# A rearranged first gather, narrower block columns, biases folded into the expert weights, and earlier, whole sums on GpSimd

### What does this kernel compute?

```python
xn = layernorm(x)                                  # x: 4 x 2048 x 256
# attention: a scan over 2048 steps of each batch row, H = 128
Q, K, V = xn @ Wq.T + bq, xn @ Wk.T + bk, xn @ Wv.T + bv
u = k / (norm(k) + EPS);  Au = A @ u;  denom = 1 + u . Au
A = A - outer(Au, Au) / denom;  M = M + outer(v, (k . q) * Au / denom);  o = M @ q
attn = O @ Wo.T + bo
# experts: top 2 of 8, gates normalised over the two
y_e = xn @ We[e].T + be[e]
out = x + attn + sum over the two chosen e of gate_e * y_e
```

### Which lines change?

The factored blocks of both halves of a chunk now stand in the same columns: ScalarE copies the first half's block beside the second's, one gather product takes both halves, VectorE takes them out with two copies, and panels, updates and trailing subtractions cover 160 columns where they covered 224. The mean-free x makes its first column redundant, so row 0 of each expert's weights is subtracted from all rows, x's first column is set to 1 in the rows that are sent, and row 0 holds the expert's bias plus the output bias; gates, their transposes and the fourth product of the projection go. In the last stage, x has five buffers and both x and the first expert output are loaded earlier; GpSimd sums each group in one instruction, three groups between the two blocks of pairs. VectorE's adds come in another order, the last group is added and stored in halves, and the second set of block transposes comes two pairs later.

```diff
-    Y_AFTER = 24
+    Y_AFTER = (24, 26)
     V_AFTER = SLOTS
+    XIN = 5
+    EARLY = 3
...
             dve_at.add((s, n, "H", it))
+            if it % 2:
+                act_at.add((s, n, "M", it))
...
-                pWork = pP[:].rearrange("p b n -> p (b n)").rearrange("p (c r) -> p c r", c=BLK)
+                pWork = [t[:].rearrange("p b n -> p (b n)").rearrange("p (c h r) -> p c h r", c=BLK // 2, h=2)
+                         for t in (pP, pU)]
+                picks = ident[:].rearrange("p (h r) -> p h r", h=2)
...
+        def right_of(j):
+            return slice(HALF + BLK * (j + 1), 2 * P)
...
+            def load_x_again(k):
+                sp.dma_start(xin[k % XIN][:], x_v[k]).then_inc(in_loaded[k % XIN], 16)
+
+            def load_y0(k):
+                if k >= 2:
+                    sp.wait_ge(in_summed, k - 1)
+                sp.dma_start(yin0[k % 2][:], ys_v[0][k]).then_inc(in_loaded[k % XIN], 16)
+
+            for k in range(EARLY):
+                load_x_again(k)
...
+            sp.wait_ge(product, max(product_at.at[s, HALVES, "F", 0] for s in range(NS)))
+            sp.dma_start(first_row[:], we[0:1, :].rearrange("a n -> (a n)").partition_broadcast(P)).then_inc(fold_loaded, 16)
+            sp.dma_start(be_land[0:1], be_bo[0:E, :].unsqueeze(0)).then_inc(fold_loaded, 16)
+            sp.dma_start(bo_land[0:1, :], be_bo[E:E + 1, :]).then_inc(fold_loaded, 16)
...
+                if n == PAIRS + SLOTS:
+                    for s in range(SLOTS):
+                        sp.wait_ge(ys_sent[s], uses(s, PAIRS) * 32)
+                    load_y0(0)
+                    load_y0(1)
+                elif n == FIRST_PAIRS + SLOTS:
+                    for k in range(2, XIN):
+                        load_y0(k)
...
+                if k + XIN < K:
+                    load_x_again(k + XIN)
+                    load_y0(k + XIN)
...
-                pool.wait_ge(labelled, 2 * q + 2)
+                pool.wait_ge(xT_full, 2 * QK * (q + 1))
+                gp.memset(rows_q[:, :, 2:3], 1.0).then_inc(labelled, 1)
+                pool.wait_ge(labelled, 3 * q + 3)
...
+            def add_in(k):
+                pool.wait_ge(in_loaded[k % XIN], 32 * (k // XIN + 1))
+                gp.tensor_tensor(xin[k % XIN][:], xin[k % XIN][:], yin0[k % 2][:], ALU.add).then_inc(in_summed, 1)
...
+                for k in range(EARLY) if j == 0 else range(EARLY, K):
+                    add_in(k)
...
+                elif step == "V" and it % 2:
+                    act.wait_ge(product, product_at.at[s, n, step, it])
+                    tiles = grp(pair_of(s)[it // 2])
+                    copy(GR[0:HALF, tiles, HALF:P], GR[0:HALF, tiles, 0:HALF]).then_inc(by_act, 1)
...
-                    copy(GR[:, grp(g), BLK * (j + 1):2 * P], pP[:, :, BLK * (j + 1):2 * P]).then_inc(panel_kept, 1)
+                    copy(GR[:, grp(g), right_of(j)], pP[:, :, right_of(j)]).then_inc(panel_kept, 1)
...
+            dve.wait_ge(we_loaded, 16)
+            dve.wait_ge(fold_loaded, 48)
+            for c in range(DC):
+                st.done(v.tensor_tensor(we_sb[:, c], we_sb[:, c], first_row[:], ALU.subtract))
+            st.wait()
+
+            def fold_bias():
+                v.tensor_tensor(we_sb[0:1, 0].rearrange("p (e n) -> p e n", e=E), be_land[0:1],
+                                bo_land[0:1, :].unsqueeze(1).broadcast_to([1, E, D]), ALU.add).then_inc(we_folded, 1)
+
+            def take_blocks(part):
+                for h in range(2):
+                    rows64 = slice(HALF * h, HALF * (h + 1))
+                    ins = v.tensor_copy(work[rows64, part * (BLK // 2):(part + 1) * (BLK // 2)], pWork[part][0:HALF, :, h])
+                    if h == 0:
+                        st.done(ins)
+                return ins
 
             dve.wait_ge(consts3, 1)
             for j in range(NJ):
                 dve.wait_ge(blocks_gathered, 2 * j + 1)
-                v.tensor_copy(work[:, 0:BLK // 2], pWork[:, 0:BLK // 2])
+                take_blocks(0)
+                if j == 0:
+                    fold_bias()
                 dve.wait_ge(blocks_gathered, 2 * j + 2)
-                v.tensor_copy(work[:, BLK // 2:BLK], pWork[:, BLK // 2:BLK]).then_inc(blocks_copied, 1)
+                take_blocks(1).then_inc(blocks_copied, 1)
...
-                        v.tensor_tensor(GR[:, grp(g), BLK:2 * P], GR[:, grp(g), BLK:2 * P],
-                                        pU[:, :, BLK:2 * P], ALU.subtract).then_inc(update_done, 1)
+                        v.tensor_tensor(GR[:, grp(g), right_of(j)], GR[:, grp(g), right_of(j)],
+                                        pU[:, :, right_of(j)], ALU.subtract).then_inc(update_done, 1)
...
+            def add_first(k, b0=0, b1=B):
+                par = k % 2
                 dve.wait_ge(in_summed, k + 1)
-                v.tensor_tensor(obuf[par][:], obuf[par][:], xin[par][:], ALU.add).then_inc(out_ready, 1)
+                dve.wait_ge(out_full, k + 1 + (b0 > 0))
+                if k >= 2:
+                    dve.wait_ge(out_stored[par], k // 2 * 16)
+                else:
+                    for s in (2 * k, 2 * k + 1):
+                        dve.wait_ge(ys_sent[s], uses(s) * 32)
+                v.tensor_tensor(obuf[par][:, b0:b1], pOut[:, b0:b1], xin[k % XIN][:, b0:b1], ALU.add)\
+                    .then_inc(out_kept, 1)
+
+            def add_second(k, b0=0, b1=B):
+                par = k % 2
+                dve.wait_ge(y1_loaded[par], k // 2 * 16 + 16)
+                dve.wait_ge(out_kept, k + 1 + (b0 > 0))
+                v.tensor_tensor(obuf[par][:, b0:b1], obuf[par][:, b0:b1], yin1[par][:, b0:b1], ALU.add)\
+                    .then_inc(out_ready, 1)
...
+            for k in range(K):
                 low_ot(k)
+                if k + 1 < K:
                     scale_v(k + 1, k + 1)
                     mask_pt(k + 1)
+                if k:
+                    add_second(k - 1)
+                if k + 1 < K:
+                    add_first(k)
+            for b0, b1 in ((0, B // 2), (B // 2, B)):
+                add_first(K - 1, b0, b1)
+                add_second(K - 1, b0, b1)
...
-                    mm(pOut[:, b], O_lo[:, b], wo_hi[:], start=False, stop=False)
-                    ins = mm(pOut[:, b], gT[0:GROWS], bebo4[:, b], start=False, stop=True)
+                    ins = mm(pOut[:, b], O_lo[:, b], wo_hi[:], start=False, stop=True)
+                    if isinstance(k, int) and k == K - 1 and b == B // 2 - 1:
+                        ins.then_inc(out_full, 1)
...
-                    for h in range(2):
-                        at = HALF * h + BLK * j
-                        ins = mm(pWork[HALF * h:HALF * (h + 1), c], GR[:, :, at + c], ident[:, at:at + BLK],
-                                 start=True, stop=True)
+                    ins = mm(pWork[c // (BLK // 2)][0:HALF, c % (BLK // 2)], GR[:, :, HALF + BLK * j + c],
+                             picks[:, :, BLK * j:BLK * (j + 1)], start=True, stop=True)
...
+                if j == 0:
+                    pe.wait_ge(we_folded, 1)
...
-                c0 = BLK * (j + 1)
+                c0 = right_of(j).start
```

More of the change, by code:

```diff
@@ L135, in build @@
     NIT64 = len(scales64) - 1
-    GROWS = B * 3 * (E + 1)
     X16 = 64.0
@@ L284, in build @@
         ident = sb("ident", [P, P])
-        gates = sb("gates", [P, NP, E + 1])
+        SD = sb("SD", [P, NP])
         with ExitStack() as s0:
@@ L291, in build @@
         wo_lo = sb("wo_lo", [P, D], F32R)
-        bebo4 = sb("bebo4", [GROWS, B, D], F32R)
-        g_parts = sb("g_parts", [P, NP, 3, E + 1])
         wo_land = sb("wo_land", [P, D])
[L295 to L299, removed]
+        xin = [sb(f"xpre{i}", [P, B, D]) for i in range(3)]
+        sb("pad_r", [P, 512])
         with ExitStack() as sm:
@@ L313, in build @@
                 PTm = sb_in(sw)("PTm", [P, B, P])
+            with ExitStack() as sw:
+                sb_in(sw)("skip_xs", [P, (SLOTS - MAIN_SLOTS) * (2 * ROW + 4)])
+                be_land = sb_in(sw)("be_land", [P, E, D])
             ring2 = sb("ring2", [P, QT_TILES, D + 4])
@@ L318, in build @@
             weight = sb("weight", [P, NP, RANKS])
-            chosen_w = sb("chosen_w", [P, NP // 2, E])
+            bo_land = sb("bo_land", [P, D])
             place = sb("place", [P, NQR, RANKS, QT_TILES], I32)
@@ L390, in build @@
                 psC = ps("psC", [P, RANKS, QT_TILES, E])
+            with ExitStack() as s2r:
+                first_row = sb_in(s2r)("first_row", [P, E * D])
             with ExitStack() as s2f:
@@ L418, in build @@
                 with ExitStack() as sw:
-                    xin = [sb_in(sw)(f"xin{i}", [P, B, D]) for i in range(2)]
+                    xin += [sb_in(sw)(f"xin{i}", [P, B, D]) for i in range(XIN - EARLY)]
                 work = sb("work", [P, BLK, BLK])
@@ L434, in build @@
                 upper = sb("upper", [P, P])
-                gst = sb("gst", [P, P])
             with ExitStack() as s3:
```

(118 more changed lines are left out.)

### What did one profiled run look like?

One profiled execution on the slowest core, in us unless ns is written; L12 is line 12 of the kernel. 1 busy time (PEld: TensorE's weight loads), 2 busy tenths in 40 slices (PEclk: granted clock), 3 DMA queues, 4 the chain that ended last, 5 costly groups with the idle time before them and its releaser, 6 DMA issues. The chain is left out here.

```text
span 757.5 us, 16495 instructions
## 1 busy us (share of the span) xinstructions
PE 702.4 (93%) x5389; PEld 601.7 (79%) x5389; DVE 530.4 (70%) x1214; ACT 416.6 (55%) x965; POOL 407.6 (54%) x442
## 2 busy tenths in 40 slices
PE   6898988987999999899999999999899979999995
PEld 3576655666998899799888878788788868999995
DVE  5789866789576948986659965154369964677686
ACT  4668766757748855993026545544236526444441
POOL 4003777647788778800237777720147878243442
PEclk9999997999999999999869999999999999999998
DMA  9602654302322271000057667630048875889997
GB/s 285 219 29 77 194 151 153 126 29 78 107 92 78 93 208 38 1 2 3 22 144 205 198 191 215 203 111 0 15 120 251 258 215 205 288 256 303 285 294 236
DMA packets 96894, 113.24 MB, mean 149 GB/s; under 512 B 8908, under 2 KB 87352, under 8 KB 96568
## 3 DMA queue, kind: packets, MB, share of 16 engines
q1 hardware_dynamic: 83000, 74.43, 34.2%
q0 software_dynamic: 13824, 37.91, 13.9%
HBM read 59.71 MB, written 52.59 MB: 148 GB/s over the span
## 5 line engine op out<-in xcount | busy, mean ns | idle before, releaser
L897 POOL DMA_INDIRECT ys<-xs x144 | 149.3, 1037 | 74.1 <-ACT xs L945 42.4
L755 POOL DMA_INDIRECT rows<-ring,place x128 | 125.2, 978 | 43.2 <-issue 41.0
L1802 PE MATMUL pYb<-we_sb,xsT 128*128 x576 | 146.0, 395 | 2.0 <-ACT xsT L945 1.0
L1802 PEld LDWEIGHTS pYb<-we_sb,xsT 128*128 128x128 f32 x576 | 104.8, 196 | 22.1 <-issue 9.8
L1623 PE MATMUL qb<-wq,qx 128*128 128x392 f32 x256 | 96.0, 524 | 11.0 <-DVE qkv L1206 11.0
L945 ACT ACTIVATE xs<-pYb,xs 128x256 f32<-128x256 f32 x144 | 60.4, 471 | 79.7 <-PE pYb L1802 79.7
L1623 PEld LDWEIGHTS qb<-wq,qx 128*128 128x128 f32 x256 | 49.1, 201 | 46.6 <-issue 14.5
L1412 DVE SCALAR_TENSOR_TENSOR Vr<-bank,twoI 128x512 f16<-128x512 f32 x123 | 74.8, 678 | 12.5 <-PE bank L1722 12.5
L945 ACT ACTIVATE xsT<-pYb 128x512 f32<-128x512 f32 x72 | 42.9, 597 | 53.3 <-PE pYb L1790 53.3
L929 POOL TENSOR_TENSOR xin<-xin,yin 128x1024 f32<-128x1024 f32 x16 | 38.6, 2413 | 61.6 <-DMA yin<-ys 61.5
L945 ACT ACTIVATE Xr<-bank 128x512 f16<-128x512 f32 x100 | 57.3, 612 | 9.9 <-PE bank L1735 7.6
(11 more groups left out here) (242 smaller groups left out, 1623.8 us busy)
## 6 DMA issues: line engine op xcount, KB each, us to landing
xs<-rows SPq DMA_DIRECT2D x144, 129.0 KB, 2.7
yin<-ys SPq DMA_DIRECT2D x32, 512.0 KB, 6.5
ring<-in_x SPq DMA_DIRECT2D x16, 512.0 KB, 8.7
xin<-in_x SPq DMA_DIRECT2D x16, 512.0 KB, 5.5
out<-obuf SPq DMA_DIRECT2D x16, 512.0 KB, 3.7
v_dram<-qkv SPq DMA_DIRECT2D x16, 256.0 KB, 2.6
GR<-v_dram SPq DMA_DIRECT2D x16, 256.0 KB
ys<-xs POOLq DMA_INDIRECT x144, 3.3
```

The lines of the kernel that those rows point to most:

```text
L755: gp.indirect_dma_start(rows[r], bass.IndirectOffsetOnAxis(ap=place[:, q, r, t:t + 1], axis=0), ring[q % 3][:, t, columns(r)], None).then_ ...
L897: gp.indirect_dma_start(ys[r], bass.IndirectOffsetOnAxis(ap=xs[slot][:, t, id_of(r)].bitcast(I32), axis=0), xs[slot][:, t, x_of(r)], None) ...
L1802: ins = mm(pYs[n % 2][:, t], xsT[n % 2][:, t, c], we_sb[:, c, bass.ds(at, D)], start=(c == 0), stop=(c == DC - 1))
```

### What were the times without the change?

| what | value |
|---|---|
| time, median of 3 (range) | 753.64 us (752.57 to 754.05) |
| profiled execution, its own time | 759.23 us |
| its span | 757.5 us |
| TensorE matmul busy | 702.4 us (93%) |
| VectorE / ScalarE / GpSimd busy | 530.4 / 416.6 / 407.6 us |
| data moved | 113.24 MB |
| pairs of the second block, until the last stage | 539 to 637 us of the span |
| last stage | 637 to 757.5 us of the span |

### What was predicted before the run?

TensorE was taken to set the pace through pairs, panels and most of the last stage, with DMA nearly as full in the last; savings of 13 + 5 + 2 + 12 = 32 us gave about 721 us, 80% range 709 to 733.

### What happened to the run time?

Faster: a run takes 3.4% less time than it did.

The kernel takes 726.99 us (median of 4 runs, 723.19 to 733.49) against 753.82 us before, a ratio of 0.966 with a 95% interval of 0.958 to 0.973. The profiled execution took 728.14 us, its span 726.4 us. The execution of before that was profiled was a long one (759.23 us against the median of 753.82), and 4.0 us of the difference between the two spans lie ahead of the first gather, where the granted clock of before was 0.93 to 0.96 in several windows.

A forecast was written before the change was run, and what follows sets the result against it.

The forecast's parts named there:

- Panels and updates: Panels and updates: eight products at 160 columns take about 1.27 us against 1.68 at 224, so 32 runs give back 13 us.
- Second gather: Second gather, two runs of 4.89 us: half the instructions, with twice the columns, need half the time, minus 5 us.
- The stall of 3.53 us on the factoring: Wait on the factoring: two more pairs cover it, but transposes stand closer to the last panels, so minus 2 us.
- First gather: First gather: saves as much as the second, but VectorE must fold the weights first, so counted as 0.
- Last stage, minus 12 us: Last stage: fewer products and transposes, earlier loads and a split end, less a charge for DMA and VectorE, leave minus 12 us.
- 7.5 for the fourth product: Last stage: the fourth product takes 0.12 us, four in each of 16 steps, so dropping it gives 7.5 us.
- 2 for the transposes of the gates: Last stage: dropping 16 transposes of the gates at 0.12 us gives 2 us more.
- 4 for earlier loads: Last stage: earlier loads remove waits like the one leaving TensorE at 5.54 of 7 us, about 4 us in all.
- 1 for the split end: End of the last stage: splitting it gives perhaps 1 us.
- 2 taken back for DMA and VectorE: Last stage: 6.3 us steps ask more than 298 GB/s and VectorE slows beside GpSimd's sums, so 2 us are taken back.
- The way to the other side (755 us): DMA binds last stage, copies and subtractions the panels; fold costs first pairs 8 us against 7 gained; slower: chance 0.03.

### Why was the prediction right, and where its sum was off?

The main cause first. The kernel became faster by 26.8 us (753.8 to 727.0), and 14.7 us of it come from the last stage (120.3 to 105.6 us), where TensorE sets the pace: without the fourth product and the transposes of the gates its busy time there fell from 108.6 to 97.8 us, and its idle time from 11.7 to 7.8. With a fourth product put back in each projection the stage took 110.8 us. The shorter steps need their loads early: with VectorE's adds in their new order and the loads of x and the first expert output put back to two groups ahead, behind the store, VectorE waited for GpSimd's sums and the stage took 121.5 us, although TensorE's work stayed short; with the same loads five groups ahead it took 105.4. The second cause is the narrower columns: with 224 columns in place of 160 the stretch of the panels took 60.2 us against 49.8. There the change also takes back 6.0 us: three whole sums of GpSimd stand in that stretch, and without them it took 43.8 us.

- *The time: 721 us, range 709 to 733.* Measured 727.0. Direction and range held; the gain was 27 us where 32 were forecast, and its parts were off in both directions: that the sum came as near as it did is in part luck.
- *Panels and updates, 32 runs at 1.27 us in place of 1.68: minus 13 us.* The run takes 1.25 us, so the size per run was right, and the columns are worth 10.4 us in isolation. But the stretch gave only 5.5 us net. The step that failed is the one that charged GpSimd's slowing of VectorE to the last stage alone. The diff puts three sums between the two blocks of pairs, where VectorE feeds TensorE each 2.6 us. Two of VectorE's products, 0.59 us elsewhere, lasted 4.75 us beside two sums of 4.70 us; TensorE stood 4.07 us, and the granted clock of the next 6 us was 0.76. With the sums left out the stretch gains 11.5 us: TensorE's busy time falls from 51.6 to 38.9 us, 12.7 of the 13, and its idle time rises from 3.7 to 4.9, as it now waits for VectorE's subtraction more often (3.4 us in 8 waits in that run, 1.5 us in one wait in the kernel before).
- *Second gather, half the instructions in half the time: minus 5 us.* Mis-sized: a run went from 4.89 to 3.83 us, so two runs gave 2.1 us. The 64 records of before took 0.08 us each, the 32 of after, with twice the columns, 0.12 us: the cost of a record, taken as fixed, rose by over half.
- *The stall of 3.53 us on the factoring: minus 2 us.* It is 2.00 us now, but waits of 0.70 and 1.16 us are new behind it, the second ahead of the first product of the last stage, as the transposes come two pairs later. In the whole block TensorE stood 6.1 us before and 6.8 after, so the term gave nothing. The block still gained 5.1 us, 2.1 from the gather and nearly all the rest, with what the longer waits took, from the clock, which the sum had not counted: in the kernel before it was granted at 0.66 in the 5 us after the second run of gather products and at 0.72 in the 6 us after the stall; in the same places after, 1.00. Behind the gather a run of eight products took 3.58 us, behind the stall four transposes 1.02 and eight products 3.20, where after shows 1.89, 0.60 and 1.89: 3.4 us in all. The windows of before, then of after:

```profile
555.00:560.00 5.00, 5.00 (x21) 4.10 (x20) 4.68 (x8) 1.45 (x4) 0.11 (x1) 0.66 0.42 114
...
612.00:618.00 6.00, 5.68 (x29) 4.82 (x30) 2.89 (x6) 1.02 (x3) 4.75 (x5) 0.72 0.73 220
```

```profile
543.00:548.00 5.00, 5.00 (x29) 4.42 (x28) 4.79 (x9) 2.65 (x6) 2.97 (x2) 1.00 0.65 184
...
600.00:606.00 6.00, 5.30 (x40) 4.49 (x38) 3.48 (x5) 1.73 (x4) 4.47 (x6) 1.00 0.60 182
```

- *First gather: 0, as VectorE folds the weights first.* It gave 2.1 us, as much as its two runs of gather products became shorter (4.91 and 4.92 to 3.86 and 3.75 us). The fold runs while TensorE gathers and waits for its first token tiles, and the pairs start 10.9 us after the gather in place of 13.0.
- *Last stage, minus 12 us: 7.5 for the fourth product, 2 for the transposes of the gates, 4 for earlier loads, 1 for the split end, 2 taken back for DMA and VectorE.* These terms add up to 12.5; the stage gave 14.7. Read by TensorE they came out well: its busy time fell by 10.8 us, where products and transposes were to give 9.5, its idle time by 4.0, where loads and the split end were to give 5, and the 2 us taken back were not due. The windows of the whole stage, before and after:

```profile
637.21:757.50 120.29, 108.57 (x939) 106.80 (x939) 85.45 (x79) 47.36 (x99) 49.99 (x34) 0.98 0.84 266
```

```profile
620.84:726.40 105.56, 97.81 (x860) 96.74 (x860) 79.99 (x81) 43.24 (x84) 38.09 (x18) 0.99 0.87 276
```

The waits of before had a path that the prediction does not name. VectorE shows no wait for a sum in that stage; TensorE waited for the gates, which GpSimd copied behind a sum that waited for its load (2.7 us in three waits; this one makes the 5.54 of 7 us that the prediction read). Timeline of GpSimd and TensorE before:

```profile
657.16 2.36 POOL L929 TENSOR_TENSOR xin<-xin,yin 128x1024 f32<-128x1024 f32 x1 [10.64 <-DMA yin<-ys]
659.46 0.28 POOL L904 COPY gst<-g_parts 128x108 f32<-128x108 f32 x1
...
659.79 0.33 PE L1852 MATMUL pG<-ident,gst 128*128 128x128 f32 x1 [1.46 <-POOL gst L904]
```

The change takes out the gates and moves the loads, and no run separates the two: what late loads cost under the new order of adds is not what they cost before. Taken back from the change one at a time, the two main terms do not add: the product is worth 5.2 us there and the loads ahead, under the new order of adds, 15.9. With that order the stage goes at the slower of TensorE's step and the loop from store to load to sum to add. The charge for DMA was not due: with all loads inside the stage and TensorE in steps of 6.28 us, DMA moved 337 to 366 GB/s in 15 us windows; such windows of before showed 302 to 335 at a share of 1.00 to 1.01. A DMA share of 1.0 did not mean that no more could be had. VectorE did slow beside the sums, as the last section shows, but in the last stage the views show TensorE waiting for it only once, 1.4 us near the end.

- *The way to the other side (755 us): DMA holds the last stage, copies hold the panels, the fold holds up the pairs.* None of the three came. The first was near: with the loads two groups ahead and the adds in their new order the last stage does not gain at all, but from the loads' distance, not from the bytes.

What stays open: the runs of this kernel spread over 10 us (723.2 to 733.5), those with the sums in pieces or with all loads five ahead in the last stage over 1.7 to 2.8 us. But without the early sums the runs spread over 7.3 us, and with these sums and 224 columns over 2.6, so the early sums do not account for the spread by themselves, and no trace shows the execution of 733.5 us. Nor does a trace show whether the clock of the kernel before falls in the second block in every execution, and no run isolates why it does not fall there after.

### What carries over to other kernels?

Before work is moved to an idle engine or an idle time, look at what runs beside it: GpSimd's three sums gained nothing by standing in the panel stretch and cost 6.0 us there; with all loads and sums back in the last stage, five groups ahead, the kernel took 721.7 us, 5.3 less than the change. A load that waits behind a store of the same loop is bound to the loop's length; here more buffers, so that it runs five groups ahead, gave all that the stage has in the change, with no byte less to move. And when two limits lie close together, as TensorE's step of 6.9 us and the loop of the loads here, look at what a change does to both: the shorter step, with the loads behind the store and the adds in their new order, gave nothing in the last stage. What it gives with late loads and the old order was not run.

### What did the runs show of the hardware?

VectorE and GpSimd hold each other up by the instruction, and by operands. In the last stage of the kernel after, one sum of GpSimd ran from 701.60 to 704.10 us (timeline; the first line is the same add some steps earlier, where no sum runs):

```profile
652.83 1.21 DVE L1556 TENSOR_TENSOR obuf<-obuf,yin 128x1024 f32<-128x1024 f32 x1
...
701.60 2.50 POOL L906 TENSOR_TENSOR xin<-xin,yin 128x1024 f32<-128x1024 f32 x1 [3.78 <-DMA yin<-ys]
...
702.61 0.69 DVE L1534 TENSOR_TENSOR PTm<-pPT,upper 128x512 f32<-128x512 f32 x1 [0.76 <-PE pPT L1805]
...
703.22 1.96 DVE L1556 TENSOR_TENSOR obuf<-obuf,yin 128x1024 f32<-128x1024 f32 x1
```

The add with both inputs in SBUF, begun at 703.22, takes 1.96 us; where no sum runs it takes 1.21 to 1.22 us. The difference, about 0.75 us, is near the 0.9 us that the sum still had to go. The mask's product, with one input in PSUM, took 0.69 us beside the same sum and 0.68 where none runs. The other way round, a sum begun at 676.10 us, 0.05 us behind a product of VectorE with two inputs in SBUF, took 2.86 us, where the shortest took 2.36. Sums cut to a quarter let VectorE in between: its two products took 1.53 us beside them, 4.75 us beside whole ones. The Trainium skill states this rule (page "SBUF — State Buffer", section "Who interferes with whom"): a VectorE instruction with two SBUF inputs contends with a GpSimd instruction that reads SBUF; it calls this an exclusive lock, and the order of issue decides who is blocked. These numbers agree with it.

Cutting the sums cost GpSimd 1.0 us more for two groups (5.72 against 4.70 us), and still made the kernel faster by 6 us, 721.0 against 727.0.

The gather products of the kernel before, 32 columns each, took as long at half the clock as at the full one: 64 records in 4.92 us at a granted clock of 0.50 (the 1.2 GHz level) in the first gather, in 4.89 us at 1.00 (2.4 GHz) in the second. Windows of before, within the two runs:

```profile
381.30:386.10 4.80, 4.80 (x65) 4.78 (x64) 0.00 (x0) 0.61 (x1) 0.00 (x0) 0.50 0.50 129
...
543.10:547.90 4.80, 4.80 (x65) 4.77 (x64) 0.00 (x0) 0.84 (x2) 1.94 (x2) 1.00 0.15 55
```
